# Causal masks written into PSUM by ScalarE instead of by matmuls, and a new order of the loop body

## What was changed

ScalarE writes each bank's mask by a copy of an f32 table `causal` (128 x 81, broadcast over four heads), and the products accumulate onto it; the mask matmuls and their two bf16 tables are gone. The table's last 17 columns are zero. Two more small changes: in `project_turned` and `weigh_cross` only the first matmul into a bank has `start`. The lists of all five engines get a new order, with other banks and another assignment of pieces to stages: cross scores move from the turn of `seq[4]` to that of `seq[3]`, the output projection and the following norm from `seq[0]` to `seq[1]`, the maxima and half of the scores from `seq[1]` to `seq[2]`. The diff below is cut to its core; of the new order TensorE's list and VectorE's list are given as names.

```diff
-        eyes_b = sb("eyes_b", [128, NSEG * SEG], BF16)
-        causal_b = sb("causal_b", [128, SEG], BF16)
+        causal = sb("causal", [128, KEYS])
...
+            def set_mask(name):
+                p = at(name)[:, 0:4 * KEYS].rearrange("i (n k) -> i n k", n=4)
+                return copy(p, causal[:].unsqueeze(1).broadcast_to([128, 4, KEYS]))
...
+                if seq[1] is not None:
+                    free(act, "max1", n - 1, 1)
+                    set_mask("max1")
...
             def project_turned(name):
...
-                    last = mm(at(name)[:, S * n:S * (n + 1)], wqkv[:, lo + 128 * n:lo + 128 * (n + 1)], xnT[:])
+                    last = mm(at(name)[:, S * n:S * (n + 1)], wqkv[:, lo + 128 * n:lo + 128 * (n + 1)], xnT[:], start=n == 0)
...
             def weigh_cross(g):
...
-                    last = mm(at("u")[32 * r:32 * (r + 1), S * g:S * (g + 1)], v0[:, head, :], z0[:, head, :])
+                    last = mm(at("u")[32 * r:32 * (r + 1), S * g:S * (g + 1)], v0[:, head, :], z0[:, head, :], start=g == 0)
...
             def maxima(half):
-                for h in range(2):
-                    p = at(f"max{2 * half + h}")[:, 0:4 * KEYS].rearrange("i (n k) -> i n k", n=4)
-                    part = slice(SEG * h, SEG * (h + 1))
-                    mm(p[:, :, 0:SEG], eyes_b[part, :],
-                       causal_b[part, :].unsqueeze(1).broadcast_to([SEG, 4, SEG]), stop=False)
...
+                    pe.wait_ge(mask0_set, done[3])
+                    pe.wait_ge(k0_summed, done[3])
+                    passed(pe, pe_passed)
+                    maxima(0).then_inc(max01_filled, 1)
```

More of the change, by code:

```diff
@@ L327, in build @@
[L327 to L331, removed]
-            ("down", 7, 0, (out_ready,)),
[L333 to L338, removed]
+            ("shift", 4, 1, (shift_ready,)),
@@ new lines, in build @@
+            ("score0", 1, 1, (probs0_ready,)),
+            ("score1", 2, 1, (probs1_ready,)),
+            ("xs0", 4, 3, (z0_masked,)),
+            ("xs1", 0, 3, (z1_masked,)),
+            ("xnT", 2, 2, (xnT_ready,)),
+            ("hnT", 6, 0, (hnT_ready,)),
+            ("xs2", 4, 3, (z2_masked,)),
+            ("xs3", 5, 3, (z3_masked,)),
+            ("k0", 2, 2, (k0_rotated,)),
+            ("q0", 0, 2, (q0_rotated,)),
+            ("gate", 7, 0, (gate_ready,)),
+            ("k1", 4, 2, (k1_rotated,)),
@@ new lines, in build @@
+            ("q1", 2, 2, (q1_rotated,)),
+            ("pv0", 1, 1, (o0_ready,)),
+            ("pv3", 5, 1, (o3_ready,)),
+            ("pv1", 4, 1, (o1_ready,)),
+            ("u", 3, 3, (u_kept,)),
+            ("pv2", 5, 1, (o2_ready,)),
+            ("lin", 6, 0, (sT_ready,)),
+            ("qkv", 4, 4, (rests_ready,)),
+            ("pv", 5, 3, (c0_ready,)),
+            ("oT1", 7, 1, (oT1_ready,)),
+            ("v0", 1, 2, (v0_kept,)),
+            ("c0T", 5, 3, (c0T_ready,)),
+            ("oT0", 6, 1, (oT0_ready,)),
@@ L339, in build @@
+            ("down", 7, 0, (out_ready,)),
+            ("wo", 5, 3, (r_ready,)),
+            ("max0", 2, 2, (max0_ready,)),
+            ("max1", 3, 2, (max1_ready,)),
+            ("out", 6, 1, (x1_ready,)),
+            ("max2", 0, 2, (max2_ready,)),
+            ("max3", 1, 2, (max3_ready,)),
+            ("score2", 5, 2, (probs2_ready,)),
+            ("score3", 3, 2, (probs3_ready,)),
+            ("v1", 0, 2, (v1_kept,)),
         )
@@ L438, in body @@
                     other_weights()
+                if seq[2] is not None:
+                    sp.wait_ge(q0_rotated, done[3])
+                    passed(sp, sp_passed)
+                    for odd in range(2):
+                        sp.dma_start(rs[odd::2, 0 * BANK:2 * BANK], rb[1 - odd::2, 0 * BANK:2 * BANK]).then_inc(swapped0_in, 16)
+                    sp.wait_ge(q1_rotated, done[3])
+                    passed(sp, sp_passed)
+                    for odd in range(2):
+                        sp.dma_start(rs[odd::2, 2 * BANK:4 * BANK], rb[1 - odd::2, 2 * BANK:4 * BANK]).then_inc(swapped1_in, 16)
                 if seq[4] is not None:
@@ L447, in body @@
                                      qk_dram.rearrange("t (d r g) s -> r (t d) g s", r=GROUP, g=GROUP)[r]).then_inc(stacks_in, 16)
+                if seq[0] is not None:
+                    sp.wait_ge(out_ready, done[1])
+                    passed(sp, sp_passed)
+                    sp.dma_start(out[bass.ds(seq[0], 1), :, :].rearrange("b s d -> (b s) d"), out_sb[:]).then_inc(out_stored, 16)
                 if seq[2] is not None:
[L449 to L456, removed]
                     if first(seq[2]):
@@ L502, in body @@
             def body(n, seq, done):
+                if seq[0] is not None:
+                    nc.gpsimd.tensor_tensor(x1b[:], x1[:], b2_rep[:], ALU.add)
+                if seq[2] is not None:
+                    pool.wait_ge(ms0_ready, done[3])
+                    nc.gpsimd.tensor_tensor(st0[:, 6:7], st0[:, 4:5], nhalf[:], ALU.pow).then_inc(rms0_ready, 1)
                 if seq[3] is not None:
+                    pool.wait_ge(z0_masked, done[4])
+                    passed(pool, pool_passed)
+                    clamped(0).then_inc(z0_clamped, 1)
                     pool.wait_ge(z1_masked, done[4])
@@ L519, in body @@
[L519 to L540, removed]
@@ L550, in body @@
                     nc.gpsimd.tensor_copy(kall[:, :, :, SEG:SEG + 1], mk)
+                if seq[3] is not None:
+                    pool.wait_ge(z3_masked, done[4])
+                    passed(pool, pool_passed)
+                    clamped(3).then_inc(z3_clamped, 1)
+                    pool.wait_ge(z2_masked, done[4])
+                    passed(pool, pool_passed)
+                    clamped(2).then_inc(z2_clamped, 1)
+                if seq[0] is not None:
+                    pool.wait_ge(gate_ready, done[1])
+                    nc.gpsimd.tensor_tensor(ug[:], tanh_gate[:], half_gate[:], ALU.mult).then_inc(tanh_step, 1)
+                    pool.wait_ge(tanh_step, done[1])
+                    nc.gpsimd.tensor_tensor(ug[:], ug[:], half_gate[:], ALU.add).then_inc(silu_ready, 1)
+                if seq[2] is not None:
                     pool.wait_ge(xnT_hi_ready, done[3])
@@ L631, in body @@
+                if seq[0] is not None:
                     act.wait_ge(oT1_filled, done[1])
                     copy(oT[:, 4:8, :].rearrange("p c s -> p (c s)"), at("oT1")).then_inc(oT1_ready, 1)
+                if seq[1] is not None:
+                    free(act, "max0", n - 1, 1)
+                    set_mask("max0").then_inc(mask0_set, 1)
+                if seq[2] is not None:
+                    act.wait_ge(c0T_filled, done[3])
+                    copy(c0T[:], at("c0T")[:, 0:S]).then_inc(c0T_ready, 1)
@@ L657, in body @@
[L657 to L662 removed]
+                    free(act, "max3", n - 1, 1)
+                    set_mask("max3").then_inc(mask3_set, 1)
+                    act.wait_ge(shift_filled, done[2])
@@ L663, in body @@
+                    copy(shift_b[0:2 * H, :], at("shift")[0:2 * H, 0:S]).then_inc(shift_ready, 1)
+                    values(1).then_inc(v1_kept, 1)
+                    act.wait_ge(score1_filled, done[2])
+                    exp_self(1).then_inc(probs1_ready, 1)
+                    act.wait_ge(score2_filled, done[2])
+                    exp_self(2).then_inc(probs2_ready, 1)
                 if seq[2] is not None:
@@ L687, in body @@
                     gated().then_inc(gate_ready, 1)
-                if seq[1] is not None:
-                    act.wait_ge(score2_filled, done[2])
-                    exp_self(2).then_inc(probs2_ready, 1)
+                if seq[2] is not None:
+                    if first(seq[2]):
+                        act.wait_ge(consts_cast, 1)
+                    free(act, "max2", n, 2)
+                    set_mask("max2")
+                if seq[3] is not None:
+                    act.wait_ge(z3_clamped, done[4])
+                    exp_cross(3)
+                    act.wait_ge(z2_clamped, done[4])
+                    exp_cross(2).then_inc(z2_exp, 1)
+                    act.wait_ge(u_filled, done[4])
+                    copy(u[:], at("u")).then_inc(u_kept, 1)
+                if seq[2] is not None:
+                    copy(xnT_hi[:], xnT[:]).then_inc(xnT_hi_ready, 1)
+                    if first(seq[2]):
+                        copy(wv_hi[:], wqkv[:, 2 * INNER:]).then_inc(wv_hi_ready, 1)
+                if seq[4] is not None:
+                    act.wait_ge(inputs_in, done[5] * 32)
+                    copy(wT[:], maskT[:], scale=0.5, bias=0.5)
             pipeline(act, body)
@@ L727, in cast_tables @@
                 V.tensor_copy(ident_b[:], ident[:])
-                for s in range(NSEG):
-                    V.tensor_copy(eyes_b[:, SEG * s:SEG * (s + 1)], stage2[:, SEG:2 * SEG])
-                V.tensor_copy(causal_b[:], stage2[:, 0:SEG])
+                V.memset(causal[:, SEG:KEYS], 0.0)
```

(183 more changed lines are left out.)

375 lines of the change are left out of this document (126 added, 249 removed).

## The computation

```python
# layer 0, cross attention
q, k, v = query @ Wq + bq, key_in @ Wk + bk, key_in @ Wv + bv      # split into 16 heads of 8
scores = q @ k.T / sqrt(8)
scores = 0.5 * (scores * mask) + 0.5 * scores
attn = softmax(clip(scores, -50, 50))
resid = query + (attn @ v) @ Wo + bo
x = (resid - mean(resid)) * rsqrt(var(resid) + LN_EPS) * gamma + beta
# layer 1, self attention in segments, then the feed-forward block
pooled = rms_norm(mem_out.mean(axis=1), mem_pool_norm_w)
mem_tok = broadcast(pooled @ to_mem_tokens_w)                      # 16 equal memory tokens
q, k, v = split(rms_norm(x, attn_norm_w) @ to_qkv_w)               # 16 heads of 64
q, k = rope(q), rope(k)
kf, vf = concat([k_extra, persist_k, k]), concat([v_extra, persist_v, v])
mask = causal & same_segment | (key < P)
probs = softmax(where(mask, q @ kf.T / 8, -1e30))
x = x + (probs @ vf) @ to_out_w
a, g = split(rms_norm(x, ff_norm_w) @ ff_w1 + ff_b1)
x = x + (silu(g) * a) @ ff_w2 + ff_b2
```

## Baseline

| quantity | value |
|---|---|
| time, median of 3 runs | 1434.27 us |
| time of the profiled execution | 1432.96 us |
| its span | 1431.2 us |
| TensorE (matmul) busy | 1381.2 us, 97% |
| VectorE busy | 1043.6 us, 73% |
| ScalarE busy | 790.7 us, 55% |
| GpSimd busy | 817.5 us, 57% |
| share of TensorE in the chain that ended last | 95% |
| DMA qk_dram<-qk_parts, from issue to landing, median | 4.1 us |
| DMA rs<-rb, from issue to landing, median | 2.4 us |

### One profiled run, no edit

How to read it: one execution, slowest core, us unless ns; L and a number is a source line. 1 busy time by engine, 2 the same in 40 slices (tenths; PEclk the granted TensorE clock), 3 DMA queues, 4 the chain that set the end, 5 groups by cost and what they waited for, 6 DMA issues and landing times.

```text
span 1431.2 us, 54338 instructions
## 1 busy us (share of the span) xinstructions
PE 1381.2 (97%) x20771; PEld 1220.9 (85%) x20771; DVE 1043.6 (73%) x3025; ACT 790.7 (55%) x1933; POOL 817.5 (57%) x1169
## 2 busy tenths in 40 slices
PE   2699999999999999999999999999999999999996
PEld 1588898898898888888889889889888888888986
DVE  4567777777777777777777777777777777777763
ACT  1346556556556555655655655655655565565553
POOL 1445655655655665665565565565566566556553
PEclk9889999999999999999999999999999999999999
DMA  6432322222232232222232222223223222223210
GB/s 186 122 102 73 101 102 76 97 102 80 92 104 86 89 101 91 86 101 102 72 101 102 72 100 102 78 95 103 87 87 103 92 86 101 99 75 101 102 42 30
DMA packets 106145, 133.13 MB, mean 93 GB/s; under 512 B 16309, under 2 KB 88522, under 8 KB 105994
## 3 DMA queue, kind: packets, MB, share of 16 engines
q1 hardware_dynamic: 106122, 132.81, 28.1%
HBM read 41.04 MB, written 24.61 MB: 46 GB/s over the span
## 4 chain that ended last, share of the span: by engine, by line
PE 95%; DMA 2%; DVE 1%; ACT 1%; SPq 0%; issue 0%; POOL 0%; POOLq 0%; ACTq 0%; DVEq 0%
PE psum L927 17%; PE psum L963 12%; PE psum L976 10%; PE psum L1006 9%; PE psum L990 6%; PE psum L969 5%; PE psum L983 5%; PE psum L940 5%; PE psum L1121 4%; PE psum L934 4%; PE psum L954 2%; PE psum L920 2%; PE psum L921 2%; PE psum L922 2%; PE psum L1042 2%; PE psum L1019 2%
## 5 line engine op out<-in xcount | busy, mean ns | idle before, releaser
L620 ACT ACTIVATE probs<-psum 81x512 f32<-81x512 f32 x256 | 151.0, 591 | 283.8 <-PE psum L969 283.8
L927 PE MATMUL psum<-xnT,wqkv 128*128 128x128 f32 x2048 | 267.3, 279 | 0.0
L737 DVE TENSOR_TENSOR ra<-psum,rope 128x512 f32<-128x512 f32 x256 | 174.7, 683 | 100.7 <-PE psum L927 100.7
L927 PEld LDWEIGHTS psum<-xnT,wqkv 128*128 128x128 f32 x2048 | 246.9, 194 | 0.2 <-ACT xnT L568 0.2
L537 POOL TENSOR_TENSOR ug<-tanh_gate,half_gate 128x384 f32<-128x384 f32 x64 | 64.2, 1003 | 281.3 <-ACT half_gate L611 281.3
L500 POOL TENSOR_SCALAR z<-z 77x512 f32<-77x512 f32 x256 | 156.7, 621 | 99.6 <-DVE z L742 99.6
L742 DVE TENSOR_TENSOR z<-psum,wT 77x512 f32<-77x512 f32 x256 | 163.6, 680 | 42.8 <-PE psum L934 42.8
L963 PE MATMUL psum<-qT,kall 64*81 64x64 f32 x4096 | 177.2, 237 | 0.0
L746 DVE TENSOR_REDUCE mx<-psum 128x4 f32<-128x324 f32 x256 | 119.5, 488 | 78.0 <-PE psum L954 78.0
L963 PEld LDWEIGHTS psum<-qT,kall 64*81 64x81 f32 x4096 | 159.5, 149 | 18.0 <-issue 12.5
L737 DVE TENSOR_TENSOR rb<-psum,rope 128x512 f32<-128x512 f32 x256 | 174.0, 680 | 0.0
(11 more groups left out here) (137 smaller groups left out, 2577.9 us busy)
## 6 DMA issues: line engine op xcount, KB each, us to landing
rs<-rb SPq DMA_DIRECT2D x256, 256.0 KB, 2.4
qk_dram<-qk_parts SPq DMA_DIRECT2D x64, 307.5 KB, 4.1
qk_stack<-qk_dram SPq DMA_DIRECT2D x256, 76.9 KB
seq_in<-in SPq DMA_DIRECT2D x64, 166.5 KB
out<-out_sb SPq DMA_DIRECT2D x64, 64.0 KB, 1.6
maskT<-in SPq DMA_DIRECT2D x64, 38.5 KB
vall<-memv_dram SPq DMA_DIRECT2D x128, 4.0 KB, 1.9
ctx_all<-in SPq DMA_DIRECT2D x5, 320.0 KB, 6.1
```

What stands on the lines that cost most here:

```text
L620: return nc.scalar.activation(probs[:, 4 * t:4 * t + 4, :].rearrange("k n i -> k (n i)"), at(f"score{t}")[0:KEYS, :], ACT.Exp, scale=float ...
L737: last = V.tensor_tensor(dst[:, place(name)].rearrange("p (c i) -> p c i", c=4), p, rope[:, n, :].unsqueeze(1).broadcast_to([128, 4, S]), ...
L927: last = mm(at(name)[:, S * n:S * (n + 1)], wqkv[:, lo + 128 * n:lo + 128 * (n + 1)], xnT[:])
```

## Forecast, written ahead of the run

The prediction took TensorE to bound the kernel: 1434.3 us, less 27.5 for the mask matmuls, plus 2 for stalls and edges, gave 1409 us, with a range of 1398 to 1430 us.

## On the chip

Change in run time: -2.5%.

The kernel after takes 1397.59 us (median of 4 runs, 1395.3 to 1398.35), against 1434.22 us before, beside which it ran. The ratio is 0.9746, with a 95% interval of 0.9731 to 0.976.

What follows compares the result with a forecast made beforehand.

Steps and rivals of the forecast that it cites:

- TensorE bounds the kernel: Steady stretch: TensorE busy for all of 64.40 us at full clock, VectorE with 48.74 us of work, ScalarE 37.46.
- The mask matmuls cost 0.43 us a turn: TensorE: two pairs of mask matmuls a turn, 0.22 and 0.21 us between starts, removed; 27.5 us over 64 turns.
- A row's own 0.28 us: TensorE's mask matmuls: the duration of a row, not taken as the price because the drains overlap.
- The copies on ScalarE are off the path: ScalarE: four added copies of 324 columns, 0.50 us each, about 2 us a turn; ScalarE near 14.4 of 20.8 us.
- the `start` flags cost nothing: Matmuls into PSUM banks: the changed flags were forecast to have no visible cost.
- The new order can win nothing in steady state: TensorE's list: it never waits in steady state, so reordering can only lose; no gain was counted.
- Every input is in time: Cross scores, turned `xn` and shift matmul: inputs arrive a few tenths of a us early; 2 us allowed for stalls and edges.
- The way to the slower side: VectorE, GpSimd or DMA loop exceeds 20.8 us; TensorE waits about 0.6 us a turn, ending near 1445 us; slower chance 0.12.

## Looking back

### Why the prediction came out as it did

The main cause of the gain is the one that was forecast: the four mask matmuls left TensorE, the only engine that sets the time. With them put back into the new order the kernel took 1422.4 us instead of 1397.6, 24.8 us more; with them left out of the old order it took 1407.4 us instead of 1434, 26 to 27 us less. The new order gave the remaining 10 to 12 us, by fewer changes in TensorE's list between small-tile matmuls (64 rows or columns of the array or fewer) and full ones. That such a change costs about 0.1 us is shown by two moved pieces. That these changes make up the whole remainder is argued.

- **TensorE bounds the kernel.** Right. It is busy for all of 64.40 us of a steady stretch in both kernels, and the fall of a turn by 0.614 us (21.216 to 20.602), times 58 steady turns, is 35.6 of the 35.9 us by which the span fell.
- **The mask matmuls cost 0.43 us a turn, 27.5 us in all, read from the distance between starts.** The price of a turn is right, and measured twice: a turn rose by 0.45 us with them and fell by 0.43 without them. The total is 2 to 3 us too high: the kernels differed by 24.8 and 25.9 us, as the price comes back in the 58 steady turns (25 us) and hardly in filling and emptying, not in 64 turns. A row's own 0.28 us would have given 36 us, and would have hit the measured total by accident, with the wrong cause.
- **The copies on ScalarE are off the path.** Right. They were estimated at 0.50 us and take 0.44 us each, 113.5 us in all. With them taken off and the matmuls back, a turn rose by the price of the matmuls, so taking them off gave nothing back. The forecast that the `start` flags cost nothing holds for `u`, which takes 1.01 us in both kernels; for the projections it was not looked at alone.
- **The new order can win nothing in steady state, as TensorE never waits there.** Wrong, and this is the step that put the time outside the range. That TensorE has no idle time was read as if its list held nothing but work. A busy row also holds the cost of changing from one form of matmul to another. The six full matmuls of the cross projections (qkv), unchanged, took 0.82 us between small-tile pieces in the old order and 0.62 between full ones in the new. Moving just them, and keeping VectorE's part of the chain in time, took a turn of the old kernel from 21.21 to 21.04 us and the kernel from 1433.2 to 1426.5 us. Moving six others, those of the linear half of the feed-forward (`lin`), in between two small-tile pieces cost 0.20 us a turn in the new order, besides a wait. Over the whole list, counting as small every form with 64 rows or columns or fewer (the 32 columns of the shift matmul too), a turn changes between small and full 14 times in the old order and 12 times in the new. Two changes fewer at 0.09 to 0.10 us would be 0.18 to 0.20 us, against 0.18 measured. This last step is argued and not shown: only the changes around two pieces were moved, and not every change has that price (0.03 us on entering a full bf16 piece).
- **Every input is in time, by a few tenths of a us; 2 us were allowed for stalls.** Nearly right: TensorE's row of waits is empty in the steady part, and filling and emptying cost the same (200.7 and 200.4 us). The tenths are real, though. Two single moves ran into them: in the old order 0.6 us of delay of one VectorE result made the cross scores wait for their trip through DRAM and took the whole gain back (1433.1 us), and in the new order 0.75 us of delay of one piece cost a bank wait of 0.14 us a turn.
- **The way to the slower side, a loop longer than TensorE's turn,** did not occur in the change. It is what the moved projections showed in the old order, at up to 0.5 us a turn.

The sum by measured terms: 58 turns x (0.43 + 0.18) us = 35.4 us, against 27.5 - 2 = 25.5 us forecast.

The Trainium skill says in its page "TensorEngine Tiling (Array Packing)", section "Key Properties", that changing the tiling mode drains TensorE. The trace agrees as far as it shows: each change next to the moved pieces cost 0.09 to 0.10 us. From the Trainium skill's page "TensorE: Matmul & The Clock Gate", section "Wait — 56ns, not 53.3ns?", an estimate for a mask matmul of 256 columns is 256 / 2.4 GHz + 2.5 ns = 109 ns, 0.22 us for a pair; the starts are 0.21 to 0.22 us apart.

### What to carry to other kernels

Where an engine is busy without a gap, its list can still be shortened without taking work away: measure the distance between starts of the same piece next to different neighbours. Here it was the full pieces that became shorter next to each other; the small ones took the same beside either (in both kernels 1.01 us for `u`, the weighing of the cross values, and 0.62 us for `weigh(2)`, a quarter of the weighing of the self-attention values). Price removed work by that distance, not by the duration of its row. Before moving a piece, look at what follows it on the other engines, since a gain of 0.2 us a turn is lost to a list that hands over 0.6 us later. Look too at what else uses its bank.

### What the runs showed that was not expected

- A change between small-tile and full f32 matmuls costs TensorE 0.09 to 0.10 us at either side of the full piece, and shows in no row of waits: the row before is simply followed later (qkv 0.22 to 0.32, `lin` 0.77 to 0.86). Single matmuls show where: in the kernel before, one 128x128 f32 matmul is followed after 0.112 us, the first of `qkv` behind a small-tile piece after 0.213, and the last of the output projection, ahead of one, after 0.208. Whether the array empties there or weights come late, no run here separates.
- The single bf16 matmul of the shift, with its 32 columns, acts as a small tile: the transposes of `u` in front of it take 0.53 us, and 0.44 in front of a full piece. The kernel before, then the kernel after:

```profile
627.09 0.60 PE L1042 MATMUL psum<-cross_w,u 128*128 128x128 f32 x4
627.62 0.23 PE L1047 MATMUL psum<-ident_b,mt 128*32 128x128 bf16 x1
```

```profile
622.74 0.60 PE L1082 MATMUL psum<-cross_w,u 128*128 128x128 f32 x4
623.18 0.60 PE L982 MATMUL psum<-cross_w,o 128*128 128x128 f32 x4
```

- A full bf16 piece between full f32 ones is cheap but not free. `less_maxima(2)`, four matmuls between projections of q and k, takes 0.22 us in the old order and adds nothing to the projections ahead of it, but the first f32 matmul behind it is followed after 0.165 us instead of 0.112. The first of `lin`, behind another such piece, shows the same 0.165.
- In the old order with the projections moved, the trip of the cross operands through DRAM and back, with its issue, ended up to 8.4 us after VectorE's last write, and it varied by at least 0.5 us from turn to turn (the cross scores started 7.83 to 8.40 us after it, the late ones waiting for the trip). The kernel before left it 8.43 us and the kernel after 8.18 us, and neither shows a wait in its steady part.
